# Cross-attention on one core: the maximum over the scores taken in two parts in steps 1 to 3, with six matmuls on zeros ahead of the scores of step 4

## The diff under test

In steps 1, 2 and 3 the maximum is taken over columns 0 to 1023 (the banks that `early_keys(0, ...)` and `early_keys(1, ...)` fill) once these are written, and over columns 1024 to 3071 once all scores are there; a third instruction takes the larger of the two maxima for each partition. All other steps keep the single pass. In step 3 alone, TensorE runs six matmuls of zeros, 128x128 by 128x128, into bank `A` between `spread_max(3)` and `o_to_rows(1, 1, Bk)`; their result is not read.

```diff
--- before.py
+++ after.py
@@ -80,7 +80,7 @@
         s_copy = two("s_copy", [P, SW], BF16)
         all_nonzero = sb("all_nonzero", [P, SW], BF16)
         one_col, total, count_copy = sb("one_col", [P, 1], BF16), sb("total", [1, 1]), sb("count_copy", [1, 512])
-        gmax_p, bias = two("gmax_p", [P, 1]), two("bias", [P, 1])
+        gmax_p, gmax_a, gmax_b, bias = (two(n, [P, 1]) for n in ("gmax_p", "gmax_a", "gmax_b", "bias"))
         upper, warm = sb("upper", [P, P]), sb("warm", [P, P])
         o_sb = two("o_sb", [P, G, S])
         den_c, rden = sb("den_c", [P, T, HEADS]), sb("rden", [P, T, HEADS])
@@ -308,6 +308,8 @@
         s_gamma6, s_beta6, s_z6, s_last_zero, s_last_tr, s_last_den, s_last_attn, s_var_dve = sems(
             "s_gamma6", "s_beta6", "s_z6", "s_last_zero", "s_last_tr", "s_last_den", "s_last_attn", "s_var_dve")
         s_wq1, s_wk1, s_q0, s_k0, s_q0p, s_k0p, s_oa, s_ob = sems("s_wq1", "s_wk1", "s_q0", "s_k0", "s_q0p", "s_k0p", "s_oa", "s_ob")
+        s_early, s_part = sems("s_early", "s_part")
+        PARTED = (1, 2, 3)
         act_warm = sb("act_warm", [P, 1])
         s_last_aT, s_last_aTc, s_last_y, s_last_st, s_last_agg, s_last_var, s_last_rstd, s_last_g, s_last_z, s_last_out = sems(
             "s_last_aT", "s_last_aTc", "s_last_y", "s_last_st", "s_last_agg", "s_last_var", "s_last_rstd",
@@ -541,7 +543,7 @@
                 after(pe, s_exp, 2 * m - 1)
                 early_keys(0, slice(0, 2))
                 late_keys(2)
-                early_keys(1, slice(0, 2))
+                early_keys(1, slice(0, 2)).then_inc(s_early, 1)
                 late_keys(3).then_inc(s_late, 1)
                 after(pe, s_exp, 2 * m)
                 early_keys(2, slice(0, 1))
@@ -692,6 +694,8 @@
                         if b == 2:
                             pe.wait_ge(s_wo, 16)
                         out_project(b - 2, A)
+                    else:
+                        keep_warm(A, 6)
                     if has(b - 1):
                         pe.wait_ge(s_bias, m + 1)
                         o_to_rows(b - 1, j, Bk)
@@ -896,11 +900,25 @@
         @block.vector
         def _(dve):
             def score_max(m):
-                dve.wait_ge(s_s, m + 1)
-                after(dve, s_zero, m - 1)
-                after(dve, s_tr, m - 1)
-                nc.vector.tensor_scalar(s_copy[m % 2][:, :], s_ps[:, :, :].rearrange("p a n -> p (a n)"), SCALE, None,
-                                        ALU.mult, ALU.max, accum_out=gmax_p[m % 2][:, :]).then_inc(s_max, 1)
+                flat = s_ps[:, :, :].rearrange("p a n -> p (a n)")
+                if m in PARTED:
+                    dve.wait_ge(s_early, m + 1)
+                    after(dve, s_zero, m - 1)
+                    k = PARTED.index(m)
+                    nc.vector.tensor_scalar(s_copy[m % 2][:, 0:1024], flat[:, 0:1024], SCALE, None,
+                                            ALU.mult, ALU.max, accum_out=gmax_a[k % 2][:, :]).then_inc(s_part, 1)
+                    dve.wait_ge(s_s, m + 1)
+                    nc.vector.tensor_scalar(s_copy[m % 2][:, 1024:SW], flat[:, 1024:SW], SCALE, None,
+                                            ALU.mult, ALU.max, accum_out=gmax_b[k % 2][:, :]).then_inc(s_part, 1)
+                    dve.wait_ge(s_part, 2 * k + 2)
+                    after(dve, s_tr, m - 1)
+                    nc.vector.tensor_tensor(gmax_p[m % 2][:, :], gmax_a[k % 2][:, :], gmax_b[k % 2][:, :], ALU.max).then_inc(s_max, 1)
+                else:
+                    dve.wait_ge(s_s, m + 1)
+                    after(dve, s_zero, m - 1)
+                    after(dve, s_tr, m - 1)
+                    nc.vector.tensor_scalar(s_copy[m % 2][:, :], flat, SCALE, None,
+                                            ALU.mult, ALU.max, accum_out=gmax_p[m % 2][:, :]).then_inc(s_max, 1)
 
             def score_bias(m):
                 dve.wait_ge(s_tr, m + 1)
```

## What the kernel has to compute

```python
B, S, E = q.shape          # 8, 256, 256
H = HEADS                  # 16
dh = E // H                # 16
res = q
qh = (q @ Wq.T).reshape(B, S, H, dh).transpose(0, 2, 1, 3)
kh = (k @ Wk.T).reshape(B, S, H, dh).transpose(0, 2, 1, 3)
vh = (v @ Wv.T).reshape(B, S, H, dh).transpose(0, 2, 1, 3)
scores = jnp.einsum('bhqd,bhkd->bhqk', qh, kh) / math.sqrt(dh)
scores = jnp.where(mask_pad == 0, NEG, scores)
scores = jnp.tril(scores)
scores = jnp.where(scores == 0, NEG, scores)
attw = jax.nn.softmax(scores, axis=-1)
out = jnp.einsum('bhqk,bhkd->bhqd', attw, vh)
out = out.transpose(0, 2, 1, 3).reshape(B, S, E)
out = out @ Wo.T + bo
return layer_norm(out + res, gamma, beta)   # EPS = 1e-06
```

## Where the time went without the edit

| engine | busy us | share of the span |
|---|---|---|
| TensorE matmul (PE) | 143.8 | 89% |
| VectorE (DVE) | 121.5 | 76% |
| ScalarE (ACT) | 91.5 | 57% |
| GpSimd (POOL) | 85.1 | 53% |

### Its profile

The page is one execution under the profiler, slowest core; times in us unless marked ns, Lnnn a source line. Parts: engine busy times, 40 slices in busy tenths (PEclk is TensorE's granted clock), DMA queues, the critical chain, the costliest instruction groups (busy, mean ns, idle before and its releaser), DMA issues.

```text
span 160.9 us, 3275 instructions
## 1 busy us (share of the span) xinstructions
PE 143.8 (89%) x1233; PEld 94.1 (58%) x1233; DVE 121.5 (76%) x187; ACT 91.5 (57%) x124; POOL 85.1 (53%) x129
## 2 busy tenths in 40 slices
PE   7988999998699998999999999999999997969841
PEld 7766655565366666666656566756666654545510
DVE  6148483858686879868985898688967898989891
ACT  3215756493739381877459564958287745666310
POOL 5000506250533126684847764874577484799980
PEclk9999999999999999999999999999999999999995
DMA  4797100410023001501060013201100100001032
GB/s 134 220 272 220 37 4 0 134 66 0 0 85 115 0 4 16 184 0 65 6 188 7 4 65 124 72 4 65 33 32 4 65 2 0 4 10 57 4 129 68
DMA packets 10832, 10.05 MB, mean 62 GB/s; under 512 B 696, under 2 KB 10816, under 8 KB 10816
## 3 DMA queue, kind: packets, MB, share of 16 engines
q1 hardware_dynamic: 10272, 9.58, 19.3%
q10 hardware_dynamic: 544, 0.26, 0.6%
HBM read 7.74 MB, written 2.10 MB: 61 GB/s over the span
## 4 chain that ended last, share of the span: by engine, by line
PE 70%; DVE 14%; ACT 8%; issue 6%; POOL 1%; DVEq 0%; ACTq 0%
PE m_ps L498 19%; PE m_ps L567 10%; PE m_ps L516 9%; PE s_ps L526 8%; PE m_ps L595 6%; PE m_ps L574 4%; PE s_ps L532 4%; ACT prob L811 4%; ACT o_sb L818 3%; DVE stats L991 3%; PE s_ps L619 3%; PE m_ps L587 2%; DVE y L986 2%; DVE attn L966 2%; PE m_ps L580 2%
## 5 line engine op out<-in xcount | busy, mean ns | idle before, releaser
L902 DVE TENSOR_SCALAR_CACHE_REDUCE s_copy<-s_ps 128x3072 bf16<-128x3072 f32 x16 | 53.7, 3353 | 14.4 <-PE s_ps L526 14.4
L392 POOL TENSOR_SCALAR_AFFINE_SELECT prob<-prob 128x512 f32<-128x512 f32 (+1 forms) x48 | 36.5, 788 | 53.0 <-ACT prob L811 52.9
L811 ACT ACTIVATE prob<-s_ps,bias 128x2048 f32<-128x2048 f32 (+1 forms) x32 | 47.6, 1538 | 5.7 <-DVE bias L908 5.7
L526 PE MATMUL s_ps<-qz,kT_b 32*128 32x256 f32 (+1 forms) x192 | 31.8, 481 | 2.3 <-ACT prob L811 1.7
L913 DVE TENSOR_TENSOR all_nonzero<-s_copy,all_nonzero 128x3072 bf16<-128x3072 bf16 x14 | 24.5, 1748 | 0.0
L526 PEld LDWEIGHTS s_ps<-qz,kT_b 32*128 32x128 f32 x192 | 15.4, 183 | 13.6 <-ACT prob L811 7.9
L532 PE MATMUL s_ps<-qz,kT_b 32*128 32x256 f32 x128 | 22.5, 426 | 0.1
L567 PE MATMUL m_ps<-prob,v 128*32 128x256 f32 x240 | 19.2, 391 | 0.0
L498 PE MATMUL m_ps<-xT_b,wq 128*128 128x256 f32 x64 | 17.0, 407 | 1.9 <-ACT o_sb L818 1.2
L818 ACT COPY o_sb<-m_ps 128x256 f32<-128x256 f32 x30 | 11.2, 372 | 9.1 <-PE m_ps L574 9.1
L516 PE MATMUL m_ps<-wv,cT_b 128*128 128x256 f32 x64 | 15.9, 392 | 0.4 <-ACT o_sb L818 0.2
(11 more groups left out here) (109 smaller groups left out, 186.2 us busy)
## 6 DMA issues: line engine op xcount, KB each, us to landing
xT_b<-in_xT_dram SPq DMA_DIRECT2D x8, 256.0 KB, 3.4
cT_b<-in_cT_dram SPq DMA_DIRECT2D x8, 256.0 KB, 3.9
x_b<-in_x_dram SPq DMA_DIRECT2D x8, 256.0 KB, 2.8
out_dram<-z SPq DMA_DIRECT2D x6, 256.0 KB, 2.1
out_dram<-y SPq DMA_DIRECT2D x3, 128.0 KB, 1.7
wv<-in_WvT_dram SPq DMA_DIRECT2D x1, 256.0 KB, 3.5
wo<-in_WoT_dram SPq DMA_DIRECT2D x1, 256.0 KB, 6.8
wq<-in_WqT_dram ACTq DMA_DIRECT2D x1, 128.0 KB, 3.6
```

The costliest lines, as they stand in the source:

```text
L392: pool.affine_select(out=diag, in_=diag, compare_op=ALU.is_ge, fill=0.0, base=0, pattern=[[0, n] for n in free] + [[1, P]], channel_multip ...
L526: return nc.tensor.matmul(s_ps[:, EARLY_BANK[strip], at:at + (heads.stop - heads.start) * S], kT_b[p][rows, j, 0:P], qz[p][rows, j, heads, ...
L811: nc.scalar.activation(prob[m % 2][:, part], s_ps[:, :, :].rearrange("p a n -> p (a n)")[:, part], ACT.Exp, bias=bias[m % 2][:, :], scale= ...
L902: nc.vector.tensor_scalar(s_copy[m % 2][:, :], s_ps[:, :, :].rearrange("p a n -> p (a n)"), SCALE, None, ALU.mult, ALU.max, accum_out=gmax ...
```

## Measured

The changed kernel took 161.34 us (median of 7 runs, 161.01 to 162.05), the kernel before 163.16 us beside it (7 runs, 162.79 to 163.47). The profiled execution took 161.34 us; its span is 159.6 us against 160.9.

A forecast was written before the change was run, and what follows sets the result against it. TensorE's own order of work was taken to set the pace for most of the time where the change acts. 163.35 us less 0.16 (0.08 each in steps 1 and 3), zeros giving nothing, made 163.2 us, range 162.7 to 163.9.

The forecast's parts named there:

- the zeros cost nothing and, with the clock already at 1.00, give nothing: Step 3: six matmuls on zeros take about 1.5 us, end at 41.45, with transposes done about 42.0, before scores at 42.2.
- The earlier maximum was to win 0.8 us a step: Steps 1 to 3: about 1.1 us hidden under the scores, less 0.3 us paid back; 0.16 us reaches the end.
- the rest turns into waiting for TensorE: Steps 1 to 3: nearly all of the 0.8 us won a step becomes waiting of the maximum for TensorE.
- The instructions that the parts add on VectorE were to cost nothing: VectorE, steps 1 to 3: second start, second read and combining instruction, an estimated 0.3 us, cost nothing as it stood idle.
- The strongest way to slower: Step 3 zeros unoverlapped, 2.5 us in all, put step 4 scores 0.7 us later: 164.0 us; slower by over 0.3%, chance 0.16.
- The way to faster that was named: Downstream of the shifted work, further waits close, for about 162.6 us; faster by over 0.3% had chance 0.22.

## Review

### Why the prediction missed

The forecast was 163.2 us, no change that counts, from a gain of 0.16 us. The kernel took 161.34 us and was 1% faster. The main cause is that the six matmuls on zeros keep TensorE's clock up in step 4. With the zeros put in alone, and the single-pass maximum kept, the kernel took 162.00 us beside 162.90, and no execution had the low mean clock that 32 of 57 executions of the kernel before had.

- **The forecast had it that the zeros cost nothing and, with the clock already at 1.00, give nothing.** The first half held: they take 1.60 us (1.5 forecast) inside a wait of TensorE for the exponential, whose rest is 0.20 us. The second half is the step that failed. It was read from one execution in which the clock stayed up. In a second profile of the same kernel TensorE stood for 1.37 us ahead of the scores of step 4, and 2 us after that the clock went from 1.00 to 0.50 for 3.4 us, which made everything behind it 1.63 us later. By the mean granted clock (0.978 to 0.982 against 0.987 and up), 32 of 57 executions of the kernel before had it, 39 of 77 of all kernels without the zeros, and 0 of 34 with them. The Trainium skill, TensorE: Matmul & The Clock Gate, Part 1, says that the clock of TensorE is set by how busy it has been recently. That the zeros end the falls, 0 of 34 executions beside 39 of 77, agrees. The same part of the Trainium skill also says that the number of slow matmuls of a kernel is "run-variable", as it depends on how the gate's own timing falls on the kernel's start. The two profiles of the kernel before agree: same code, clocks of 0.988 and 0.982.
- **The earlier maximum was to win 0.8 us a step, of which only 0.08 us in each of steps 1 and 3 reaches the end, while the 0.18 us of step 2 is lost: 0.16 us in all.** That the sum came near, 0.19 us, is luck, as it did not come from these steps. Counted from the first scores, step 1 moved the scores of step 2 by 0.02 us only. In step 2 the transposed maximum came 0.18 us sooner, as forecast, but this was not lost: the projection behind the scores of step 3 still started 0.18 us sooner. Step 3 added 0.04 us by the scores of step 4. The waits ahead of the scores of step 2, before and after, show what step 1 gave:

```profile
25.51 0.66 PE L526 MATMUL s_ps<-qz,kT_b 32*128 32x512 f32 x1 [0.29 <-ACT prob L811]
24.82 0.66 PE L528 MATMUL s_ps<-qz,kT_b 32*128 32x512 f32 x1 [0.24 <-ACT prob L815]
```

Of the 0.8 us for the maximum itself, 0.62 came in step 1 (ready 14.12 us after the first scores before, 13.50 after the change). That the rest turns into waiting for TensorE held: the maximum of step 3 is ready 0.57 us before TensorE transposes it. The kernel with everything but the earlier maximum was 0.22 us slower than the changed one (161.88 and 161.66 us on the same chip).

- **The instructions that the parts add on VectorE were to cost nothing because it is idle.** True for their time, but they were costed by duration alone, and any effect on where the others fall was put at nothing. Nine memsets on single columns in their place, with nothing else changed, made the way to step 6 shorter by 0.44 us. VectorE had stood for 0.48 us ahead of the residual addition of batch 0, in a row of the chain marked "issue", with every input there; it stood so in all three profiles of kernels without extra VectorE instructions and in none of the five profiles with them. A packet of the instruction queue goes with it: it starts 0.65 to 0.69 us after this wait in the three, it lies at 52.0 in both kernels with memsets, 0.7 us after a new gap of 0.27 us on VectorE, and at 49.0 to 49.3 in the three with the two-part maximum. This is taken to be the fetch of VectorE's instructions, now falling where the engine waits anyway; that is argued and not shown, as the profile doesn't name the engine that a packet serves. The Trainium skill, Runtime: NRT & Kernel Launch, Instruction fetch mechanics, says that crossing a block of instructions is "mostly hidden"; here it was not, by 0.48 us, if it is that.
- **The strongest way to slower was that the zeros run unoverlapped, 2.5 us in all, and push the scores of step 4 back, for 164.0 us.** It didn't happen: the twelve passes took 1.60 us, the transposes behind them end at 41.17, the exponential lets the scores go at 41.37. The way to faster that was named, shifted work closing waits downstream for 162.6, had neither the clock nor the fetch in it.

The sum, on one chip, where the change gave 1.23 us (162.89 to 161.66): 0.22 for the maximum and 0.44 for the extra instructions leave 0.57 for the clock. With the first measurement (1.82 us) the same two leave 1.16. The zeros alone gave 0.90. From the count of falls, 32 of 57, an estimate is 0.58 us if a fall costs the 1.04 us between the two medians of the kernel before (163.41 and 162.37), and 0.92 if it costs the 1.63 us of the traced one. So the clock is the largest of the three by each account. Its size is not fixed better than that: the interval of the ratio on that chip alone spans 0.6 to 1.6 us, and of the gain of the zeros alone 0.37 us shows among executions without the low clock too, which no run explains.

Open: the first scores start at 7.80 and 7.78 us in two profiles of the changed kernel, at 8.47 and 8.28 in two of the kernel before, and between 7.37 and 8.00 in four others. What differs is when the first projection gets its full speed: its first four matmuls took 1.21, 1.18, 1.88 and 1.69 us in these four, and 1.03 us in the profile with 7.37. The clock records of the traces begin, at full clock, at 5.47, 5.42, 6.83 and 6.45 us, and the first scores move by half of these differences. Why the clock rises when it does, by chance or as part of the gain, wasn't settled: the same code gave 8.47 and 8.28. Zeros in another step, which would show that it is the wait in step 3 that must be filled, were not tried.

### What to carry to other kernels

One profile is one draw of the clock. When timed runs lie above the profiled one (here 162.91 and up beside 162.65), list the mean granted clock of each before calling it steady, and look for the longest wait of TensorE; here, filling the one of 1.37 us with matmuls that ended before it did cost nothing. An "issue" piece on the chain whose inputs are all there can move with the count of instructions, as the one of 0.48 us did here, so compare a change with a kernel that has the same number of idle instructions before crediting the change.

### What the hardware showed that was not expected

- The clock fell 2 us after a wait of 1.37 us was over, with TensorE busy for 1.93 of these 2.00 us, and came back 3.4 us later: the loss stands in other rows than its likely cause.
- Nine one-column memsets that do no work put step 6 0.44 us earlier (the kernel took 162.44 beside 162.90 us in the median).
- Six matmuls on zeros in the wait of 1.37 us change no start in a trace without the fall, and lowered the median by 0.90 us.
